# Routed expert blocks of two sizes in a patch-embedding, state-space and mixture-of-experts layer

### What does this kernel compute?

```
t = layernorm(h).reshape(-1, 128)                      # 3136 tokens
hs = gelu(einsum('td,nfd->ntf', t, sw1) + sb1)         # 2 shared experts, 512 wide
shared = einsum('ntf,ndf->td', hs, sw2) + sb2.sum(0)
probs = softmax(t @ gate_w.T + gate_b)                 # 8 routed experts
top_v, top_i = top_k(probs, 2)
cw = zeros.at[token, top_i].add(top_v)
hr = gelu(einsum('td,efd->etf', t, rw1) + rb1)
oe = einsum('etf,edf->etd', hr, rw2) + rb2
out = h + shared + einsum('etd,te->td', oe, cw)
```

### What was edited?

There are still 32 routed blocks, but the first 24 have 256 slots and the last 8 have 128, so 56 tiles of 128 slots in place of 64. An expert's last 128 or fewer tokens go to a small block, all others to large ones; the small parts begin at slot 6144, or behind the large parts where these reach further. The counts, the prefix sums, the slots and the owners of the blocks are worked out for both sizes. Gather, transpose, both matmuls, gelu, the bias and the scatter take a small block's own width.

```diff
-NB = (2 * T + E * (BLK - 1)) // BLK
-SLOTS = NB * BLK
+NQ = (2 * T + E * 127) // 128
+NDBL = 24
+NB = NDBL + NQ - 2 * NDBL
+SLOTS = NQ * 128
 TILES_OF = BLK // 128
...
+def tiles_of(i):
+    return TILES_OF if i < NDBL else 1
+def first_of(i):
+    return TILES_OF * i - max(0, i - NDBL)
+def moved(i, n):
+    return 16 * sum(tiles_of(k) for k in range(i % n, i + 1, n))
...
-            return GT if ORDER[q] < NSH else BLK
+            return GT if ORDER[q] < NSH else 128 * tiles_of(ORDER[q] - NSH)
...
             def gather(i):
...
-                for t in range(TILES_OF):
-                    at = TILES_OF * i + t
+                for t in range(tiles_of(i)):
+                    at = first_of(i) + t
                     G.indirect_dma_start(out=xg[i % AHEAD][:, t, :], out_offset=None, in_=yd[:, :],
                                          in_offset=bass.IndirectOffsetOnAxis(ap=take[:, at:at + 1], axis=0)).then_inc(gathered[i % AHEAD], 16)
...
             def sort_places():
...
                 dve.wait_ge(rank_T, 1)
                 V.tensor_copy(cnt[:, :], bank[7][0:PAIR, 0:E])
                 dve.drain()
-                V.tensor_tensor(more[:, :, :], cnt[:, :].unsqueeze(2).broadcast_to([PAIR, E, NCNT]),
-                                step256[:, :].unsqueeze(1).broadcast_to([PAIR, E, NCNT]), ALU.is_gt)
-                dve.drain()
-                V.tensor_reduce(blocks[:, :], more[:, :, :], AX.X, ALU.add)
-                dve.drain()
-                V.tensor_tensor_scan(bupto[:, :], blocks[:, :], nothing[:, :], 0.0, ALU.add, ALU.max)
-                dve.drain()
-                V.tensor_tensor(blocks[:, :], bupto[:, :], blocks[:, :], ALU.subtract)
-                V.tensor_tensor(owner[:, :, :], colf[0:1, 0:NB].unsqueeze(2).broadcast_to([1, NB, E]),
-                                bupto[0:1, :].unsqueeze(1).broadcast_to([1, NB, E]), ALU.is_ge)
-                dve.drain()
-                V.tensor_scalar(shiftby[:, :], blocks[:, :], float(BLK), None, ALU.mult)
-                V.tensor_reduce(ownsum[:, :], owner[:, :, :], AX.X, ALU.add)
+                V.tensor_tensor(more[:, :, :, :], cnt[:, :].unsqueeze(1).unsqueeze(3).broadcast_to([PAIR, 2, E, NCNT]),
+                                steps[:, :, :].unsqueeze(2).broadcast_to([PAIR, 2, E, NCNT]), ALU.is_gt)
+                dve.drain()
+                V.tensor_reduce(blocks[:, :, :], more[:, :, :, :], AX.X, ALU.add)
+                dve.drain()
+                V.tensor_tensor(blocks[:, 1, :], blocks[:, 1, :], blocks[:, 0, :], ALU.subtract)
+                dve.drain()
+                V.tensor_tensor_scan(bupto[:, :, :].rearrange("t k e -> t (k e)"), anew[:, :, :].rearrange("t k e -> t (k e)"),
+                                     blocks[:, :, :].rearrange("t k e -> t (k e)"), 0.0, ALU.mult, ALU.add)
+                dve.drain()
+                V.tensor_scalar(singles[:, :], bupto[:, 0, E - 1:E], float(TILES_OF), float(TILES_OF * NDBL), ALU.mult, ALU.max)
+                V.tensor_tensor(blocks[:, :, :], bupto[:, :, :], blocks[:, :, :], ALU.subtract)
+                V.tensor_scalar(limit[:, :], bupto[:, 0, :], float(BLK), None, ALU.mult)
+                V.tensor_scalar(ends2[:, :], bupto[:, 0, :], float(TILES_OF), None, ALU.mult)
+                dve.drain()
+                V.tensor_scalar(shiftby[:, :], blocks[:, 0, :], float(BLK), None, ALU.mult)
+                V.tensor_scalar(onward[:, :], blocks[:, 1, :], singles[:, 0:1], 128.0, ALU.add, ALU.mult)
                 dve.drain()
                 V.tensor_tensor(ranks[:, :, :], bank[7][0:PAIR, 256:512].rearrange("t (e p) -> t e p", e=E),
                                 shiftby[:, :].unsqueeze(2).broadcast_to([PAIR, E, NPAIR]), ALU.add).then_inc(rank_read, 1)
-                V.tensor_scalar(ownint[:, :], ownsum[:, :], float(E - 1), None, ALU.min).then_inc(own_ready, 1)
-                dve.drain()
+                V.tensor_tensor(onward[:, :], onward[:, :], limit[:, :], ALU.subtract)
+                V.tensor_scalar(bupto[:, 1, :], bupto[:, 1, :], singles[:, 0:1], None, ALU.add)
+                dve.drain()
+                V.tensor_tensor(over[:, :, :], ranks[:, :, :], limit[:, :].unsqueeze(2).broadcast_to([PAIR, E, NPAIR]), ALU.is_ge)
+                V.tensor_tensor(owner[:, :, 0, :], starts[:, :].unsqueeze(2).broadcast_to([1, NB, E]),
+                                ends2[0:1, :].unsqueeze(1).broadcast_to([1, NB, E]), ALU.is_ge)
+                dve.drain()
+                V.tensor_tensor(over[:, :, :], over[:, :, :], onward[:, :].unsqueeze(2).broadcast_to([PAIR, E, NPAIR]), ALU.mult)
+                V.tensor_tensor(owner[:, :, 1, :], starts[:, :].unsqueeze(2).broadcast_to([1, NB, E]),
+                                bupto[0:1, 1, :].unsqueeze(1).broadcast_to([1, NB, E]), ALU.is_ge)
+                dve.drain()
+                V.tensor_tensor(ranks[:, :, :], ranks[:, :, :], over[:, :, :], ALU.add)
+                V.tensor_reduce(ownsum[:, :], owner[:, :, :, :].rearrange("o b k e -> o b (k e)"), AX.X, ALU.add)
+                V.tensor_scalar(ownlast[:, :], starts[:, :], singles[0:1, 0:1], float(E), ALU.is_ge, ALU.mult)
+                dve.drain()
+                V.tensor_tensor(ownsum[:, :], ownsum[:, :], ownlast[:, :], ALU.subtract)
                 for k, to in enumerate((eq, tie)):
                     V.tensor_tensor(to[:, :, :], hots[:, k, :, :], ranks[:, :, :].rearrange("t e p -> t p e"), ALU.mult)
                 dve.drain()
                 for k, of_ in enumerate((eq, tie)):
                     V.tensor_reduce(pos[:, k, :], of_[:, :, :], AX.X, ALU.add)
+                V.tensor_scalar(ownint[:, :], ownsum[:, :], float(E - 1), None, ALU.min).then_inc(own_ready, 1)
                 dve.drain()
...
-                V.tensor_copy(x32[i % 2][:, :], bank[6][:, 0:BLK]).then_inc(x_ready, 1)
+                n = 128 * tiles_of(i)
+                V.tensor_copy(x32[i % 2][:, 0:n], bank[6][:, 0:n]).then_inc(x_ready, 1)
...
             def rows_out(i):
                 dve.wait_ge(down_done, AT[NSH + i] + 1)
                 if i >= 2:
-                    dve.wait_ge(scattered[i % 2], 16 * TILES_OF * (i // 2))
-                V.tensor_tensor(og[i % 2][:, :, :], bank[7][:, 0:BLK].rearrange("p (t d) -> p t d", d=D),
-                                wb[i % WB][:, FO + F + FO * D:RW].unsqueeze(1).broadcast_to([128, TILES_OF, D]), ALU.add).then_inc(og_ready, 1)
+                    dve.wait_ge(scattered[i % 2], moved(i - 2, 2))
+                n = tiles_of(i)
+                V.tensor_tensor(og[i % 2][:, 0:n, :], bank[7][:, 0:n * D].rearrange("p (t d) -> p t d", d=D),
+                                wb[i % WB][:, FO + F + FO * D:RW].unsqueeze(1).broadcast_to([128, n, D]), ALU.add).then_inc(og_ready, 1)
 
...
-                        last = MM(bank[o][:, 0:BLK], wb[i % WB][:, FO + o * 128:FO + (o + 1) * 128], x32[i % 2][:, :], start=True, stop=True)
+                        last = MM(bank[o][:, 0:width(q)], wb[i % WB][:, FO + o * 128:FO + (o + 1) * 128], x32[i % 2][:, 0:width(q)], start=True, stop=True)
...
                 pe.wait_ge(act_done, FO * (q + 1))
-                for t in range(TILES_OF):
+                for t in range(tiles_of(i)):
                     for o in range(FO):
                         last = MM(bank[7][:, D * t:D * (t + 1)], gf[q % 2][:, o, 128 * t:128 * (t + 1)], wb[i % WB][:, FO + F + o * D:FO + F + (o + 1) * D],
                                   start=o == 0, stop=o == FO - 1)
```

More of the change, by code:

```diff
@@ L61 @@
 BLK = 256
-NB = (2 * T + E * (BLK - 1)) // BLK
-SLOTS = NB * BLK
+NQ = (2 * T + E * 127) // 128
+NDBL = 24
+NB = NDBL + NQ - 2 * NDBL
+SLOTS = NQ * 128
 TILES_OF = BLK // 128
-NQ = SLOTS // 128
 NSH = NG * NS
@@ L166, in tower @@
         pidf = place("pidf", [128, 1], "w")
-        step256 = place("step256", [PAIR, NCNT], "w")
-        nothing = place("nothing", [PAIR, E], "w")
+        steps = place("steps", [PAIR, 2, NCNT], "w")
+        starts = place("starts", [1, NB], "w")
+        anew = place("anew", [PAIR, 2, E], "w")
         idf = place("idf", [PAIR, NPAIR], "w")
@@ L194, in tower @@
         cnt = place("cnt", [PAIR, E], "y")
-        blocks = place("blocks", [PAIR, E], "y")
-        bupto = place("bupto", [PAIR, E], "y")
+        blocks = place("blocks", [PAIR, 2, E], "y")
+        bupto = place("bupto", [PAIR, 2, E], "y")
         shiftby = place("shiftby", [PAIR, E], "y")
+        ends2 = place("ends2", [PAIR, E], "y")
+        limit = place("limit", [PAIR, E], "y")
+        singles = place("singles", [PAIR, 1], "y")
+        onward = place("onward", [PAIR, E], "y")
+        over = place("over", [PAIR, E, NPAIR], "y")
+        ownlast = place("ownlast", [1, NB], "y")
         ownsum = place("ownsum", [1, NB], "y")
@@ L248, in tower @@
         ym = [(ym if c % 2 == 0 else ymx)[c // 2] for c in range(NG)]
-        more = place("more", [PAIR, E, NCNT], "g")
-        owner = place("owner", [1, NB, E], "g")
+        more = place("more", [PAIR, 2, E, NCNT], "g")
```

(12 more changed lines are left out.)

### Where does the old version spend its time?

How to read it: one execution, slowest core, us unless ns; L and a number is a source line. 1 busy time by engine, 2 the same in 40 slices (tenths; PEclk the granted TensorE clock), 3 DMA queues, 4 the chain that set the end, 5 groups by cost and what they waited for, 6 DMA issues and landing times.

```text
span 453.8 us, 7260 instructions
## 1 busy us (share of the span) xinstructions
PE 374.6 (83%) x2562; PEld 309.2 (68%) x2562; DVE 182.8 (40%) x566; ACT 210.6 (46%) x424; POOL 189.8 (42%) x239
## 2 busy tenths in 40 slices
PE   0596998998949878389799999999999999999400
PEld 0464866676637766389588689889889888988300
DVE  0473486747687104754872221211211211211166
ACT  2560556846253621366362355445555445544153
POOL 6014135363411300340002567677677677674300
PEclk9997699999995998856998999999999999999955
DMA  8962045920030530040220254354454345454085
GB/s 202 253 193 72 2 142 156 328 107 1 0 108 8 179 136 1 2 142 1 79 80 8 51 192 147 117 202 159 127 181 173 131 157 203 105 149 145 23 260 165
DMA packets 22680, 55.43 MB, mean 122 GB/s; under 512 B 4807, under 2 KB 10365, under 8 KB 22649
## 3 DMA queue, kind: packets, MB, share of 16 engines
q1 hardware_dynamic: 17625, 46.25, 30.9%
q0 software_dynamic: 4480, 8.46, 7.5%
q10 hardware_dynamic: 544, 0.33, 0.4%
HBM read 28.63 MB, written 7.46 MB: 80 GB/s over the span
## 4 chain that ended last, share of the span: by engine, by line
PE 54%; issue 15%; DVE 9%; DMA 8%; POOL 5%; POOLq 3%; ACT 2%; DVEq 1%; SPq 1%; ACTq 0%
PE bank L1457 12%; PE bank L1480 12%; PE bank L1467 9%; DMA Xc<-in_x 3%; DVE dT L822 2%; PE bank L1432 2%; PE bank L1219 2%; PE bank L1437 2%; PE bank L1438 2%; PE bank L1439 2%; DMA rk<-rd 2%; PE bank L1252 2%; PE bank L1504 2%; PE bank L1515 2%; PE bank L1307 1%
## 5 line engine op out<-in xcount | busy, mean ns | idle before, releaser
L607 POOL DMA_INDIRECT xg<-yd,take x64 | 62.3, 973 | 65.1 <-DVE give L1140 45.9
L758 ACT ACTIVATE gf<-bank,wb 128x256 f32<-128x256 f32 x128 | 56.3, 473 | 56.9 <-PE bank L1457 56.9
L614 POOL DMA_INDIRECT rd<-og,give x64 | 63.2, 987 | 38.1 <-DVE og L1152 22.9
L1480 PE MATMUL bank<-wb,gf 128*128 128x128 f32 x512 | 62.5, 275 | 1.1 <-DVE og L1152 1.1
L1480 PEld LDWEIGHTS bank<-wb,gf 128*128 128x128 f32 x512 | 60.4, 192 | 1.4 <-DVE og L1152 1.4
L1457 PE MATMUL bank<-x,wb 128*128 128x256 f32 x256 | 60.6, 380 | 0.5 <-DVE x L1146 0.5
L1457 PEld LDWEIGHTS bank<-x,wb 128*128 128x128 f32 x256 | 47.0, 190 | 8.8 <-DVE x L1146 0.8
L758 ACT ACTIVATE gf<-bank,vcol 128x392 f32<-128x392 f32 x64 | 35.1, 588 | 37.0 <-PE bank L1439 36.9
L1467 PE MATMUL bank<-gf,ws 128*128 128x392 f32 x128 | 44.8, 492 | 0.0
L1146 DVE COPY x<-bank 128x256 f32<-128x256 f32 x32 | 13.6, 424 | 71.7 <-PE bank L1515 71.7
L1252 PE MATMUL bank<-patchT,Wp 128*128 128x392 f32 x96 | 37.3, 514 | 0.0
(11 more groups left out here) (250 smaller groups left out, 643.7 us busy)
## 6 DMA issues: line engine op xcount, KB each, us to landing
wb<-tab SPq DMA_DIRECT2D x32, 578.0 KB, 3.3
Xc<-in_x SPq DMA_DIRECT2D x12, 784.0 KB, 6.8
rk<-rd SPq DMA_DIRECT2D x8, 392.0 KB
Tt<-kpad SPq DMA_DIRECT2D x8, 300.1 KB
raw<-in_L_ffn_rw SPq DMA_DIRECT2D x1, 2048.0 KB, 10.3
out<-osb SPq DMA_DIRECT2D x8, 196.0 KB
Tt<-kpad SPq DMA_DIRECT2D x2, 600.2 KB
Tt<-kpad SPq DMA_DIRECT2D x1, 1200.5 KB
```

Source lines behind the costliest of these rows:

```text
L607: G.indirect_dma_start(out=xg[i % AHEAD][:, t, :], out_offset=None, in_=yd[:, :], in_offset=bass.IndirectOffsetOnAxis(ap=take[:, at:at + 1 ...
L614: G.indirect_dma_start(out=rd[:, :], out_offset=bass.IndirectOffsetOnAxis(ap=give[:, at:at + 1], axis=0), in_=og[i % 2][:, t, :], in_offse ...
L758: nc.scalar.activation(gf[q % 2][:, o, 0:width(q)], bank[o][:, 0:width(q)], ACT.Gelu, bias=bias1(n, o)).then_inc(act_done, 1)
L1480: last = MM(bank[7][:, D * t:D * (t + 1)], gf[q % 2][:, o, 128 * t:128 * (t + 1)], wb[i % WB][:, FO + F + o * D:FO + F + (o + 1) * D], sta ...
```

### What were the times without the change?

| | |
|---|---|
| time, median of 3 runs (lowest to highest) | 459.9 us (452.2 to 461.32) |
| profiled execution: its own time, span | 455.62 us, 453.8 us |
| PE busy | 374.6 us (83%) |
| POOL busy | 189.8 us (42%) |
| ACT busy | 210.6 us (46%) |
| DVE busy | 182.8 us (40%) |
| PE busy in each 25 us from 275 to 400 us | 25.00 us |
| routed first matmuls, L1457 | 60.6 us, idle before them 0.5 us |
| routed second matmuls, L1480 | 62.5 us, idle before them 1.1 us |
| gathers L607, scatters L614 | 62.3 us and 63.2 us on POOL, 64 each |
| weight loads, wb<-tab | 32 of 578.0 KB, 3.3 us to landing (median) |

### Faster or slower?

The edit saved 3.2% of the run time.

| | before | after |
|---|---|---|
| time, median of 5 runs (lowest to highest) | 458.21 us (452.2 to 461.32) | 441.31 us (440.4 to 444.05) |
| ratio, 95% interval | | 0.9682, 0.9638 to 0.9726 |
| profiled execution: its own time, span | 455.62 us, 453.8 us | 444.05 us, 442.1 us |

What follows compares the result with a forecast made beforehand. TensorE was taken to set the pace from 250 to 425 us. Columns -16.6 us, tail -1.3 us and sort +0.7 us summed to about -17 us, giving 442.5 us, range 435 to 449 us.

Steps and rivals of the forecast that it cites:

- The saving per block: Routed blocks on TensorE: a small block with halved columns saves about 2.07 us of 4.22 us, eight save 16.6 us.
- That the others can follow: Routed blocks: shared units between threes of small blocks leave ScalarE, VectorE, indirect transfers and weight loads time to follow.
- The tail: After the last block: one scatter instead of two, some 1.3 us less.
- The sort: Sort on VectorE: added steps of nearly 3 us in all, most fitting into slack, 0.7 us lost.
- The rival: Small blocks bound at 3.4 us by hand-overs or a weight load, sort delaying 3 us: about 455 us; within 2%, chance 0.10.

Runs made afterwards that it cites:

- the runs beside the experiments: The kernel before the change, unchanged, run again beside the follow-up kernels: median 457.07 us.
- the second trace of the change: Profile of the same change run once more, on the same chip as the other follow-up kernels, against the kernel before: 440.25 us, ratio 0.9601.
- the first trace of the change: Profile from the first measurement of the change against the kernel before: median 441.31 us, ratio 0.9682; the profiled execution itself took 444.05 us.
- five traces with the longer sort: The change measured twice (441.31, 440.25 us), and the change with full-width small blocks (454.87 us), two transfers per small block (448.28 us) or four weight buffers (441.25 us).

### Why was the prediction right?

The main cause of the measured outcome is that TensorE sets the pace of the routed blocks and that eight of 32 blocks now have half the columns. With the small blocks computed at full width again, and all else of the change kept, the routed stretch went from 159.25 back to 173.84 us, the 173.81 us of the kernel before, and the time from 440.25 to 454.87 us.

That the time came within 1.2 us of the forecast is in part luck. The forecast added -16.6 us for the columns, -1.3 us for the tail and +0.7 us for the sort, about -17 us, and took them from a median of 459.9 us, where the five runs have 458.21 us and the runs beside the experiments 457.07 us. By the stretches of the traces the sum is -13.1 - 1.2 + 1.1, or -13.2 us, in one trace of the change and -14.6 - 2.2 + 1.3, or -15.5 us, in the other. So a saving that was too large was taken from a start that was too high.

**The saving per block, right in kind and sized a little high.** The prediction added the lengths of rows (1.89, 0.38 and 1.95 us, 4.22 us for a block of 256) and halved the rows, 2.07 us for a block and 16.6 us for eight. From start to start a large block takes 3.73 us and a small one 1.89 us, 1.84 us less, so eight save 14.7 us; the stretch of the routed blocks got shorter by 14.6 us in the second trace of the change (173.81 to 159.25 us) and by 13.1 us in the first, where one wait of 1.23 us lay among the small blocks. The mis-sized term is this one, by about 2 us. The length of a row holds the end of its last matmul, which overlaps the next row and doesn't get shorter with fewer columns: 1.89 us of length for 1.72 us to the next start with 256 columns, 1.05 us for 0.89 us with 128. Halving the lengths halved this end too; half of the 3.73 us would have been 1.87 us.

**That the others can follow: right for the change, but with less slack than the prediction said.** It named the indirect transfers among the things that have time. For a large block GpSimd issues four of them at about 1.3 us, 5.2 us. TensorE takes 3.73 us for a large block and a third of a shared unit besides; a unit is 4.86 us by its starts in the trace of the change (2.22 us for its first matmuls at 380.12 us, 2.64 us for its second ones at 385.12 us), so the sum is 5.35 us. So before the change GpSimd's time for a block was only about 0.2 us under TensorE's. That is seen in what GpSimd waits for in the kernel before, 255 to 425 us:

```profile
POOL rd L614 <- DVE og L1152: 22.6, 13, 6.9
```

22.6 us in 170 us was all the time in which it waited for a finished block, the longest wait, 6.9 us, at the end, where no gathers are left; the rest is its own issue. With the small blocks' columns halved but gathers and scatters kept at two for each block, the kernel took 448.28 us in place of 440.25 us: half of the gain is lost, since GpSimd then sets the pace at 5.18 us a block. So the halved columns make the gain, and the halved transfers are the condition without which half of it isn't had. By itself each does less: columns alone 2.0% (ratio 0.9795, interval 0.974 to 0.985), transfers alone 0.4% (0.9957, interval up to 1.0), each with the longer sort in it, both 4.0% in the same comparison (0.9601).

**The tail: right, as far as two traces tell.** One scatter fewer after the last block was put at 1.3 us. The tail behind the last matmul went from 27.94 to 26.76 us in one trace of the change and to 25.76 us in the other, 1.2 and 2.2 us less.

**The sort: the size is right, the way is not.** The added steps on VectorE were put at nearly 3 us, most of it in slack, with 0.7 us lost. From the copy of the counts to the first one-hots VectorE took 5.95 us before and 9.34 us after, 3.4 us more. Before:

```profile
219.34 0.16 DVE L1079 COPY cnt<-bank 98x8 f32<-98x8 f32 x1
...
225.29 1.23 DVE L1119 TENSOR_TENSOR Bm<-rowof,rh 98x2048 f16<-98x2048 f16 x1
```

And after:

```profile
220.89 0.16 DVE L1106 COPY cnt<-bank 98x8 f32<-98x8 f32 x1
...
230.23 1.22 DVE L1165 TENSOR_TENSOR Bm<-rowof,rh 98x2048 f16<-98x2048 f16 x1
```

The slack did take most of it: TensorE waits 0.19 and 0.40 us for one-hots, 0.6 us in all, and the one-hot matmuls over 56 columns got back 0.46 us in their second half (3.70 us after, 4.16 us before). Still the stretch from the count to the first routed matmul is 1.1 to 1.3 us longer. What is left is mostly TensorE's clock. These are matmuls of the shared unit that follows the first one-hot matmuls, in the kernel before:

```profile
235.18 0.34 PE L1439 MATMUL bank<-yh,ws 128*128 128x392 f32 x1
235.36 0.34 PE L1437 MATMUL bank<-yh,ws 128*128 128x392 f32 x1
```

and after:

```profile
237.65 0.53 PE L1487 MATMUL bank<-yh,ws 128*128 128x392 f32 x1
237.97 0.53 PE L1485 MATMUL bank<-yh,ws 128*128 128x392 f32 x1
```

0.18 us from start to start before, 0.33 us after. The unit's twelve first matmuls take 3.60 us (236.85 to 240.45 us) in place of 2.24 us (234.74 to 236.98 us), 1.4 us more. About 0.4 us of it comes back at the first routed block, whose wait for gathered rows is gone. The granted clock of the stretch, in the column behind POOL's (start:end, length, five engines with counts, clock, DMA share, GB/s), is full in the kernel before:

```profile
235.00:239.60 4.60, 4.60 (x20) 3.46 (x20) 3.65 (x5) 2.21 (x4) 0.00 (x0) 1.00 0.00 0
```

and 0.76 in the first trace of the change, a mix of the two levels, 2.4 and 1.2 GHz:

```profile
237.10:243.00 5.90, 5.90 (x20) 4.83 (x21) 3.63 (x6) 2.29 (x4) 0.00 (x0) 0.76 0.00 0
```

So two waits that add to 0.6 us came with about 1.4 us lost to the lower clock behind them. That the waits caused it isn't shown: no run took the sort's new steps away, and the kernel before has the same fall without any wait. TensorE waits for nothing there from 230 to 250 us, yet the unit behind its second one-hot matmuls runs at the lower step, and the granted clock from 243.5 to 246.9 us is 0.50:

```profile
244.00 0.53 PE L1438 MATMUL bank<-yl,ws 128*128 128x392 f32 x1
244.33 0.53 PE L1439 MATMUL bank<-yh,ws 128*128 128x392 f32 x1
```

What decides after which one-hot matmuls the clock falls stays open.

**The rival.** The prediction's way to end near 455 us was a half block that doesn't take half, because hand-overs or weight loads bound it at 3.4 us. A small block took 1.89 us, about half of a large one's 3.73 us. Among the small blocks TensorE had one wait, of 1.23 us, in one of two traces, which may have been for a weight load, and a fourth buffer for weights left the time where it was (441.25 us with it, 440.25 us without).

### What carries over to other kernels?

Before the work on the engine that sets the pace is cut, price the next one in the same loop: here TensorE needed 5.35 us a block and GpSimd's four indirect transfers 5.2 us, so halving TensorE's columns alone in a quarter of the blocks gave 2.0% and halving the transfers with them gave 4.0%. Where the two lie so close, let the transfers of a smaller block shrink with its columns. Add up starts, and not lengths, of matmul rows: 3.73 us a block in place of 4.22 us.

### What did the runs show of the hardware?

In all five traces with the longer sort, the shared unit after the first one-hot matmuls ran at 0.33 us a matmul for some 3 to 6 us; in the one trace of the kernel before it ran at 0.18 us. What TensorE did before the clock fell was two rounds of sixteen one-hot matmuls with 56 columns, each behind a short wait, of 0.2 and 0.4 us; in the kernel before, 32 with 64 columns and no wait. Behind the second 32 one-hot matmuls, which have no wait in any trace, the unit ran at 0.33 us a matmul for about 3 us in the kernel before and in three of the five traces, and at 0.18 us in the other two, those with two transfers and with four buffers. So a round of one-hot matmuls can end in the lower clock with no wait at all.

A block's weight load of 578.0 KB landed in 3.3 us as a rule, and two in the first trace of the change took 5.3 and 5.4 us, the second issued while the first was under way; the DMA engines were 97% busy from 394 to 396 us. The Trainium skill (DMA: Bandwidth & Descriptors, Issuing engines are not separate DMA queues) says that transfers issued by any engine interleave on the same 16 DMA engines; the trace agrees as far as it goes: in these two microseconds the queue of the weight loads held 78.7% of the 16 engines and that of the indirect transfers 15.6%, and VectorE waited 4.2 us, until 396.94 us, for a scatter.
